# The second attention: queries and keys mapped to each head's 64 dimensions, two heads side by side in 64-row tiles

**Profile.** How to read it: one execution, slowest core, us unless ns; L and a number is a source line. 1 busy time by engine, 2 the same in 40 slices (tenths; PEclk the granted TensorE clock), 3 DMA queues, 4 the chain that set the end, 5 groups by cost and what they waited for, 6 DMA issues and landing times. The chain is left out here.

```text
span 2519.6 us, 65288 instructions
## 1 busy us (share of the span) xinstructions
PE 2304.2 (91%) x20661; PEld 1967.9 (78%) x20661; DVE 1719.8 (68%) x4309; ACT 1469.0 (58%) x4173; POOL 766.7 (30%) x877
## 2 busy tenths in 40 slices
PE   2999998899979999999999999999999999898807
PEld 1777776788868888888888888888888888775407
DVE  6888886588856666666666666666666666577896
ACT  2666666423326666666666666666666666546965
POOL 2777774000003333333333333333333333250000
PEclk9999999599989999999999999999999999999958
DMA  3110000000000000000000000000000000000004
GB/s 90 45 39 12 14 14 3 1 1 0 0 3 4 6 5 5 5 4 5 5 5 5 4 4 5 5 5 4 4 5 5 5 5 3 5 0 1 0 0 134
DMA packets 54341, 29.26 MB, mean 12 GB/s; under 512 B 12385, under 2 KB 51938, under 8 KB 54290
## 3 DMA queue, kind: packets, MB, share of 16 engines
q1 hardware_dynamic: 54000, 28.55, 4.2%
q10 hardware_dynamic: 290, 0.07, 0.0%
HBM read 20.21 MB, written 8.39 MB: 11 GB/s over the span
## 5 line engine op out<-in xcount | busy, mean ns | idle before, releaser
L1239 POOL TENSOR_TENSOR a_probs<-a_probs,a_rden 128x410 f32<-128x410 f32 x512 | 445.2, 870 | 991.9 <-DVE a_rden L1261 991.9
L1343 ACT ACTIVATE a_probs<-bank,a_negmax 128x205 f32<-128x205 f32 x1024 | 434.2, 431 | 430.4 <-DVE a_negmax L1255 428.9
L1296 DVE TENSOR_TENSOR a_g_lo<-bank,a_g_hi 128x512 fp32r<-128x512 f32 x256 | 177.0, 692 | 304.1 <-ACT a_g_hi L1371 242.4
L1255 DVE TENSOR_REDUCE a_negmax<-bank 128x2 f32<-128x410 f32 x512 | 296.8, 580 | 64.6 <-PE bank L50 64.0
L48 PE MATMUL bank<-a_kv_hi,a_g_hi 128*128 128x206 f32 x1024 | 303.6, 297 | 4.6 <-DVE a_g_lo L1296 2.4
L1427 PE MATMUL bank<-ident,a_probs 128*128 128x128 f32 (+1 forms) x2048 | 307.7, 272 | 0.0
L1459 PE MATMUL bank<-a_kv,wq_wk 128*128 128x128 f32 x2048 | 298.1, 289 | 0.8 <-DVE a_kv L1284 0.8
L1459 PEld LDWEIGHTS bank<-a_kv,wq_wk 128*128 128x128 f32 x2048 | 249.4, 192 | 44.3 <-issue 43.2
L50 PE MATMUL bank<-a_kv_hi,a_g_lo 128*128 128x206 f32 x1024 | 282.1, 276 | 0.0
L49 PE MATMUL bank<-a_kv_lo,a_g_hi 128*128 128x206 f32 x1024 | 281.7, 275 | 0.0
L1440 PE MATMUL bank<-a_turned_probs,a_v 128*64 128x128 f32 (+1 forms) x4096 | 281.4, 278 | 0.0
(11 more groups left out here) (293 smaller groups left out, 4854.2 us busy)
## 6 DMA issues: line engine op xcount, KB each, us to landing
a_ctx<-in_ctx SPq DMA_DIRECT2D x128, 38.5 KB
x_parked<-x SPq DMA_DIRECT2D x64, 64.0 KB, 1.6
x<-x_parked SPq DMA_DIRECT2D x16, 256.0 KB, 2.9
out_x<-x SPq DMA_DIRECT2D x16, 256.0 KB, 2.3
a_mask<-in_mask SPq DMA_DIRECT2D x16, 154.0 KB, 2.5
gate_up_raw<-in_gate_up SPq DMA_DIRECT2D x1, 768.0 KB, 5.0
wq_by_dim<-in_wq SPq DMA_DIRECT2D x1, 512.0 KB, 6.1
wk_by_dim<-in_wk SPq DMA_DIRECT2D x1, 512.0 KB, 5.8
```

Of the source, the lines that this page charges most:

```text
L1239: nc.gpsimd.tensor_tensor(probs[:, s % 4, :, :], probs[:, s % 4, :, :], rden[:, 2 * s:2 * s + 2].unsqueeze(2).to_broadcast([P, 2, J]), ALU ...
L1255: nc.vector.tensor_reduce(negmax[:, 2 * s:2 * s + 2], SCORES[s % 2][:, :].rearrange("p (h j) -> p h j", h=2)[:, :, 0:J], AX.X, ALU.max, ne ...
L1296: nc.vector.tensor_tensor(g_lo[:, 512 * c:512 * c + 512], GB[:, :], g_hi[:, 512 * c:512 * c + 512].bitcast(F32), ALU.subtract).then_inc(g_ ...
L1343: e = nc.scalar.activation(probs[:, s % 4, i, :], SCORES[s % 2][:, 256 * i:256 * i + J], ACT.Exp, bias=negmax[:, h:h + 1], accum_out=den[: ...
```

**Old kernel.**

| what | value |
|---|---|
| time, median of 3 runs | 2526.09 us (2524.15 to 2526.18) |
| the profiled execution's own time; its span | 2521.42 us; 2519.6 us |
| PE, DVE, ACT, POOL busy, share of the span | 91%, 68%, 58%, 30% |
| one high part of four query products (ACT, line 1371) | 593 ns, 256 in all |
| one low part of them (DVE, line 1296) | 692 ns, 256 in all |
| maxima of two heads (DVE, line 1255) | 580 ns, 512 in all |
| exponential of one head (ACT, line 1343) and its sum read out | 431 ns and 200 ns, 1024 each |
| division of two heads' probabilities (POOL, line 1239) | 870 ns, 512 in all |

**Reference program.**

```python
heads, dim_head = 16, 64
x = layer_norm(x, ln_m_g, ln_m_b)          # the context, 77 rows
lat = layer_norm(latents, ln_l_g, ln_l_b)  # the layer's input, 128 rows
q = lat @ Wq                               # 128 -> 16 * 64
kv = concatenate([x, lat], axis=1) @ Wkv   # 128 -> 2 * 16 * 64
k, v = split(kv, 2, axis=-1)
dots = einsum('bhid,bhjd->bhij', q, k) * dim_head ** -0.5
out = einsum('bhij,bhjd->bhid', softmax(dots, axis=-1), v)
return out @ Wout
```

**Modification.** The weights of queries and keys are kept apart: per batch, 8 query products give two heads' 64 dimensions each (on the upper and the lower 64 partitions), and 8 key products (each in three parts) do the same for the 206 columns of keys. The scores of a pair of heads are then products over 64 rows, the even head's in the upper and the odd head's in the lower row tile of TensorE, into two banks. The high and low parts of queries and keys are both made on ScalarE and VectorE. The batch has four steps of four heads; each step's key products are issued in the step before. Query products, key products and the turned rows share one PSUM bank (`GB`), the turned probabilities have one bank where they had two, the scores four where they had two, and the values are kept once and not twice. The setup turns the two weights round where it multiplied them.

```diff
@@ -166,7 +166,7 @@
             (T["router"], dram["router"]), (T["router_bias"], dram["router_bias"].partition_broadcast(P)),
             (raw["gu"], dram["gate_up"].rearrange("c (s j h) -> c s j h", s=2, j=6)),
             (T["down"], dram["down"].rearrange("(j h) c -> h j c", h=P)),
-            (raw["wq"], dram["wq"].rearrange("(h d) c -> d h c", d=64)), (raw["wk"], dram["wk"].rearrange("(h d) c -> d h c", d=64)),
+            (raw["wq"], dram["wq"].rearrange("(j d) c -> d j c", d=P)), (raw["wk"], dram["wk"].rearrange("(j d) c -> d j c", d=P)),
             (raw["wv"], dram["wv"]), (T["w_out1"], dram["w_out1"].rearrange("(j d) c -> d j c", d=P)), (T["ln_cols"], dram["ln_cols"])]
 
 
...
-            for k in range(4):
-                act.wait_ge(qk_done, k + 1)
-                nc.scalar.activation(T["m"][:, 4 * k:4 * k + 4, :], bank[k][:, :].rearrange("p (h c) -> p h c", h=4), ACT.Copy, scale=64 ** -0.5).then_inc(qk_kept, 1)
+            for k in range(2):
+                act.wait_ge(qk_turned, k + 1)
+                nc.scalar.copy(T["wk"][0][:, 4 * k:4 * k + 4, :], bank[k][:, :].rearrange("p (j c) -> p j c", j=4)).then_inc(wk_hi, 1)
+            for k in range(2):
+                act.wait_ge(qk_turned, k + 3)
+                nc.scalar.activation(T["wq"][:, 4 * k:4 * k + 4, :], bank[2 + k][:, :].rearrange("p (j c) -> p j c", j=4), ACT.Copy, scale=64 ** -0.5)
 
         @block.tensor
         def _(pe):
             pe.wait_ge(loaded, 16 * count)
-            for h in range(16):
-                mm = pe.matmul(bank[h // 4][:, (h % 4) * P:(h % 4 + 1) * P], raw["wq"][:, h, :], raw["wk"][:, h, :], start=True, stop=True)
-                if h % 4 == 3:
-                    mm.then_inc(qk_done, 1)
+            for k in range(4):
+                w = raw[("wk", "wq")[k // 2]]
+                for i in range(4):
+                    mm = pe.transpose(bank[k][:, i * P:(i + 1) * P], w[:, 4 * (k % 2) + i, :], T["ident"][:, :])
+                mm.then_inc(qk_turned, 1)
 
...
-        TURN, GB, VB, SCORES, PT, NUM = bank[0], bank[1], bank[2], bank[3:5], bank[5:7], bank[7]
-        BY_ACT = (1, 4, 6)
+        GB, VB, PT, NUM, SCORES = bank[0], bank[1], bank[2], bank[3], (bank[4:6], bank[6:8])
+        Y = NUM[:, 0:P]
+        BY_ACT = (3, 6, 7)
...
+            def low_keys(n, d):
+                dve.wait_ge(k_hi_ready, 4 * n + d + 1)
+                wait(dve, scores_done, 4 * n + d - 3)
+                nc.vector.tensor_tensor(k_lo[:, 2 * d:2 * d + 2, :], two(GB)[:, :, 0:W],
+                                        k_hi[:, 2 * d:2 * d + 2, :].bitcast(F32), ALU.subtract).then_inc(k_lo_ready, 1)
...
             def step(late, n, t, p):
                 q = 1 - p
-                for s in range(8):
-                    lagging(late, n, s, 1, invert)
-                    if s % 2 and s < 7 and n is not None:
-                        low_queries(n, (s + 1) // 2)
-                    if s == 7 and t is not None:
+                for d in range(4):
+                    if d == 1 and n is not None:
+                        low_queries(n, 1)
+                    if d == 3 and t is not None:
                         low_queries(t, 0)
+                    if d == 2 and t is not None:
+                        scale_rows(t, q)
+                    if d == 2 and late is not None:
+                        add(late)
                     if n is not None:
-                        keep_max(n, s)
-                    if (s - 3) % 8 not in BY_ACT:
-                        lagging(late, n, s, 3, keep_probs)
-                    if s == 0 and t is not None:
+                        keep_max(n, d)
+                    m, s = (late, 6) if d == 0 else (n, 2 * d - 2)
+                    if m is not None and s not in BY_ACT:
+                        keep_probs(m, s)
+                    if d < 3 and n is not None:
+                        low_keys(n, d + 1)
+                    if d == 3 and t is not None:
+                        low_keys(t, 0)
+                    if n is not None:
+                        invert(n, 2 * d)
+                    if m is not None and s + 1 not in BY_ACT:
+                        keep_probs(m, s + 1)
+                    if d == 0 and t is not None:
                         normal_rows(t, q)
-                    if s == 2 and t is not None:
-                        scale_rows(t, q)
-                    if s == 4 and t is not None:
+                    if d == 2 and t is not None:
                         low_rows(t, q)
-                    if s == 7 and late is not None:
-                        add(late)
+                    if n is not None:
+                        invert(n, 2 * d + 1)
+                    if d == 2 and late is not None:
+                        statistics(late)
...
+            def high_keys(n, d):
+                act.wait_ge(k_done, 4 * n + d + 1)
+                wait(act, scores_done, 4 * n + d - 3)
+                nc.scalar.copy(k_hi[:, 2 * d:2 * d + 2, :], two(GB)[:, :, 0:W]).then_inc(k_hi_ready, 1)
...
             def step(late, n, t, p):
                 q = 1 - p
-                for s in range(8):
-                    if s % 2 and s < 7 and n is not None:
-                        high_queries(n, (s + 1) // 2)
-                    if s == 7 and t is not None:
+                for d in range(4):
+                    if d == 1 and n is not None:
+                        high_queries(n, 1)
+                    if d == 3 and t is not None:
                         high_queries(t, 0)
-                    if s == 0 and late is not None:
-                        keep_values(late, 3, q)
-                    if s % 2 == 0 and s and n is not None:
-                        keep_values(n, s // 2 - 1, p)
+                    if d == 0 and late is not None:
+                        keep_values(late, 3)
+                    if d and n is not None:
+                        keep_values(n, d - 1)
+                    m, s = (late, 6) if d == 0 else (n, 2 * d - 2)
+                    if m is not None and s in BY_ACT:
+                        keep_probs(m, s)
+                    if d == 2 and t is not None:
+                        high_rows(t, q)
+                    if d < 3 and n is not None:
+                        high_keys(n, d + 1)
+                    if d == 3 and t is not None:
+                        high_keys(t, 0)
                     if n is not None:
-                        exponential(n, s)
-                    if (s - 3) % 8 in BY_ACT:
-                        lagging(late, n, s, 3, keep_probs)
-                    if s == 3 and t is not None:
-                        high_rows(t, q)
-                    if s in (0, 4) and late is not None:
-                        keep_outputs(late, s // 4)
+                        exponential(n, 2 * d)
+                    if d == 1 and late is not None:
+                        keep_outputs(late, 1)
+                    if d == 3 and n is not None:
+                        keep_outputs(n, 0)
+                    if n is not None:
+                        exponential(n, 2 * d + 1)
+                    if m is not None and s + 1 in BY_ACT:
+                        keep_probs(m, s + 1)
...
-            def scores(n, s, p):
-
-                pe.wait_ge(g_lo_ready, 4 * n + s // 2 + 1)
-                if s == 0:
-                    pe.wait_ge(kv_lo_ready, n + 1)
-                wait(pe, exp_done, 8 * n + s - 1)
+            def scores(n, d):
+
+                pe.wait_ge(q_lo_ready, 2 * n + d // 2 + 1)
+                pe.wait_ge(k_lo_ready, 4 * n + d + 1)
+                wait(pe, exp_done, 8 * n + 2 * d - 2)
                 for i in range(2):
-                    h = slice((2 * s + i) * P, (2 * s + i + 1) * P)
-                    mm = three_products(pe, SCORES[s % 2][:, 256 * i:256 * i + J + 1], (g_hi[:, h], g_lo[:, h]),
-                                        (kv_hi[:, p, :], kv_lo[:, p, :]), True, True)
+                    for a, b in ((q_hi, k_hi), (q_hi, k_lo), (q_lo, k_hi)):
+                        for e in range(2):
+                            rows = slice(64 * e, 64 * e + 64)
+                            mm = pe.matmul(two(SCORES[d % 2][e])[:, i, 0:W], a[rows, 2 * d + i, :], b[rows, 2 * d + i, :],
+                                           start=(a is q_hi and b is k_hi), stop=(a is q_lo))
                 mm.then_inc(scores_done, 1)
 
             def turn_probs(m, s):
 
                 pe.wait_ge(scaled, 8 * m + s + 1)
-                if s >= 2:
-                    kept(pe, m, s - 2)
+                if s:
+                    kept(pe, m, s - 1)
                 else:
-                    kept(pe, m - 1, s + 6)
+                    kept(pe, m - 1, 7)
...
             def queries(n, c, p):
                 if c == 0:
                     pe.wait_ge(kv_ready, 2 * n + 2)
-                wait(pe, g_lo_ready, 4 * n + c)
+                wait(pe, k_lo_ready, 4 * n + 2 * c)
                 for i in range(4):
```

(205 more changed lines are left out.)

10 lines of the change are left out of this document (5 added, 5 removed).

**Predicted.** TensorE alone was taken to bound the second attention; 1.8 + 2.8 - 2.9 = 1.7 us less a batch, 109 us over 64 batches, less 32 us of waits, gave 2448 us, range 2408 to 2500.

**Effect.** Faster: a run takes 0.73% less time than it did.

The changed kernel takes 2506.81 us in the median of 4 runs (2504.37 to 2507.71), beside 2526.14 us for the kernel before (four runs, one more than in the table above) on the same chip: a ratio of 0.9927, 95% interval 0.9915 to 0.994. It is faster by 19.3 us, 0.30 us for each of the 64 batches, where about 78 us was forecast.

What follows compares the result with a forecast made beforehand.

Steps and rivals of the forecast that it cites:

- half of the query products removed: Second attention, TensorE: two groups of four query products fewer, at 0.91 us each, save 1.8 us a batch.
- scores in row tiles: Second attention, TensorE: score products paired in two row tiles fall from eight times 0.72 to four times 0.75 us, saving 2.8 us.
- key products added: Second attention, TensorE: eight key products in three parts, 24 instructions of 206 columns, add 2.9 us a batch.
- waits for the shared bank: Second attention: one bank, copied by ScalarE then VectorE before each reuse, loses 0.5 us a batch, 32 us in all.
- Row tiles run side by side: Score products: two row tiles work at once, as four 308-column products in the first attention start within 0.15 us.
- The way to the other side: Key groups: high and low parts queue behind exponentials, TensorE waits 0.7 us at each of four; about 2596 us; slower, chance 0.12.

**Why the prediction was wrong: right way, a quarter of the size.**

**The main cause: changes of TensorE's tile shape, which the prediction did not count.** The kernel before changed the shape eight times a batch, into the 64-column tiles of the weighing and out again, four times. The changed kernel does it sixteen times, since the scores now stand in 64-row tiles, with whole-row products on both sides of them, and the weighing is again enclosed by whole-row products. A change costs 0.138 us: with a small product over 64 rows added in the middle of each of the four key groups of a batch the kernel took 2606.7 us, with the same product over 128 rows 2535.8 us, and the 70.9 us between them are eight changes in each of 64 batches. Eight more changes are exactly what the change brings with it, so about 71 us at this price that the forecast of 78 us left out. The measured gain, 19.3 us, fell short by 59 us; the difference is what other blocks gave, below. Taking the changes away shows it from the other side: with the scores made over whole rows, in as many products of 206 columns as there were pairs, the kernel took 2462.2 us, 44.6 us less than the 2506.8 us of the change. Its blocks without the waits were 0.34 us shorter in each of the four steps of a batch (behind query products: queries 0.98 to 0.81 us, scores 0.85 to 0.74 us, the transposes after them 0.41 to 0.36 us), 88 us in all, and longer waits for the shared bank took about 44 us of it.

The Trainium skill, in "TensorEngine Tiling (Array Packing)", section "Key Properties", says that changing the tiling mode, as opposed to the tile, drains the engine. The runs here fit that: pairs that alternate between the upper and the lower tile start every 0.11 us, and only a change of the shape costs more. The price, which the section does not give, is 0.138 us a change in the runs with the small added product.

Point by point, each term of the forecast sum beside what the starts in the timelines show for one batch (means over more than 50 batches):

| term, us a batch | forecast | measured |
|---|---|---|
| half of the query products removed | -1.8 | 3 x 0.91 and 0.99 to 2 x 0.98: -1.8 |
| scores in row tiles | 8 x 0.72 to 4 x 0.75: -2.8 | 8 x 0.72 to 4 x 0.85: -2.4 |
| key products added | +2.9 | 4 x 0.84: +3.4 |
| waits for the shared bank | +0.5 | 0.37 + 0.21: +0.6 |
| all of it | -1.2 | -0.30 by the times |

- *Row tiles run side by side.* Right: a pair of score products starts every 0.11 us, the pace of one whole-row product. This was read from the first attention's four tiles, whose products followed one another in the same shape. (Four products of 308 columns in 0.15 us is less than one would take by the pace of 206 columns, 0.16 to 0.18 us, and not hardly more, as the prediction has it; nothing hangs on it.) What entering and leaving that shape costs stood in the rows on either side of those, which the prediction did not look at. In the kernel before, a string of four takes 0.15 us inside (261.90 to 262.05), but 0.24 us behind the change into the tiles (261.66 to 261.90) and 0.24 us ahead of the change out of them (262.05 to 262.29). The medians over all 64 such groups are 0.14, 0.24 and 0.25 us; TensorE had also been idle ahead of the way in, but not ahead of the way out:

```profile
261.66 0.41 PE L675 MATMUL bank<-a_k_by_head_hi,a_q_hi 32*128 32x308 f32 x4 [0.23 <-ACT a_probs L623]
...
262.29 0.72 PE L678 MATMUL bank<-a_mask_bias,identb 128*128 128x308 bf16 x4
```

The kernel before shows it in the second attention too: its four transposes took 0.36 us ahead of another whole-row product (1506.31 to 1506.67) and 0.53 us ahead of the weighing (1503.10 to 1503.63):

```profile
1503.63 1.10 PE L1440 MATMUL bank<-a_turned_probs,a_v 128*64 128x128 f32 x16
...
1506.67 0.48 PE L48 MATMUL bank<-wv_hi,a_kv_hi 128*128 128x512 f32 x1
```

- *Scores fall to 0.75 us a step, keys cost 0.7 to 0.74 us a group.* These are the terms that failed. They were priced by the inside of a string, without its two ends: the blocks measured 0.85 and 0.84 us. The queries too now end in a change (0.98 us for four, where they take 0.81 us when the scores behind them are over whole rows).
- *The waits, estimated at 0.5 us a batch and as worst around the step that projects the output.* Right in size, though the estimate had no sum behind it, so that its nearness is partly luck: 0.37 us and 0.21 us in front of the two key groups that follow query products (0.78 and 0.62 us of transposes, where 0.41 us is the pace), 37 us over 64 batches, against 32 us forecast. The place was half right: the smaller wait stands in the step that projects, the larger in front of the next batch's first key group. They were not the cause of the shortfall. But they are the next limit: with whole-row scores they grew to about 1.26 us a batch (1.07 and 0.91 us from transposes to keys, where 0.36 us is the pace), and giving queries and turned rows a bank of their own took another 37.9 us, to 2424.2 us.
- *The way to the other side*, high and low parts queueing behind the exponentials at every key group, did not happen: in the changed kernel the two key groups that do not follow query products start without any wait.

The rows of the table add up to -0.2 and not to the -0.30 us that 19.3 us in 64 batches are. The rest lies in blocks that the prediction left alone: the transposes no longer stand in front of the weighing (8 x 0.41 us without their waits, where they took 4 x 0.36 and 4 x 0.53 us, so -0.3 us), and the projection now ends in a change to row tiles (1.92 us for 1.71, +0.2 us); the values, which are products of parts like the scores, make up what is left (3.2 us for 3.3). With the roundings this is the whole change: in the two traces a batch takes 22.04 us where it took 22.37. No run took these other blocks apart. The runs with whole-row scores change the scores' weight loads as well, half as many, so their 44.6 us is not the price of the mode alone; the two runs with the small added product differ in that product's rows alone and tell it cleanly. The lower price of a change there, 0.28 us for two against 0.34 us a step around the scores, is not explained by a run: loads and the products on either side both differ.

**What to carry to other kernels.**

When products are packed into row or column tiles, count the changes of tile shape in the order of the work and price each (0.14 to 0.17 us here, more than the 0.11 us of one product of 206 columns); a short block pays it at both ends, so that packing a string of six products of 0.11 us into tiles gains less than its inside promises. Price a block from its first start to the next block's first start, between the neighbours that it will have, and not by the pace inside it. And when TensorE is relieved, look for the next wait on a single bank: half of what it gains can go there (44 of 88 us here).

**What the runs showed of the hardware that was not expected.**

- The 0.138 us a change was measured for a change into row tiles and back, between whole-row products of 206 columns; the gap shows ahead of the small product in the row tile, ahead of the product after it, and once more behind that one (0.20 to 0.21 us each where 0.11 us is the pace). The loading of the weights shows it too (PEld is TensorE's weight load): with the small product over 64 rows its load begins 0.29 us after the one before it and together with the product itself (1506.18), with the same product over 128 rows 0.11 us after the one before it and 0.10 us ahead of the product (1502.28, the product at 1502.38). So at a change the next weights were not loaded ahead. First the run with 64 rows, then that with 128:

```profile
1506.18 0.18 PEld L1529 LDWEIGHTS bank<-wk_lo,wk_hi 64*128 64x128 f32 x1
```

```profile
1502.28 0.19 PEld L1529 LDWEIGHTS bank<-wk_lo,wk_hi 128*128 128x128 f32 x1
```

- A small product is not only its own length: the 32-column product over all rows, added in each key group, cost 29.0 us in 256 places, 0.113 us each. The timeline shows 0.04 us for itself, and the product after it holding the next one back by 0.19 us instead of 0.11 us. The weight loads around it begin 0.11 us apart as if it were a product of full width (1502.17, 1502.28, 1502.39, 1502.51), which is about what it cost; that the load's turn is what it pays for was not tested.
- The normalising of a batch's rows on VectorE (SBUF to SBUF) took 335 ns on average in 200 us of the kernel before and 971 ns in the same stretch of the kernel after. Its shape is the same. In the timeline it now begins while GpSimd divides the probabilities, where it began after GpSimd's end before. First the kernel before, then the kernel after:

```profile
1515.54 0.87 POOL L1239 TENSOR_TENSOR a_probs<-a_probs,a_rden 128x410 f32<-128x410 f32 x1 [3.72 <-DVE a_rden L1261]
...
1516.54 0.34 DVE L1272 TENSOR_SCALAR a_xn<-x,x_mean,x_rstd 128x128 f32 x1
```

```profile
1511.02 0.87 POOL L1252 TENSOR_TENSOR a_probs<-a_probs,a_rden 128x410 f32<-128x410 f32 x1 [2.22 <-DVE a_rden L1275]
...
1511.05 0.92 DVE L1286 TENSOR_SCALAR a_xn<-x,x_mean,x_rstd 128x128 f32 x1
```

The Trainium skill, in "SBUF — State Buffer", section "Who interferes with whom", says that such a VectorE instruction can contend with GpSimd for a shared pair of ports, and that whichever is issued first holds them for its whole length while the other waits. The two timelines fit the contention: it began 0.03 us after the division and ended 0.08 us after it. But in every other batch of the kernel after it begins 0.07 us before the division, takes 1.02 us, and still ends 0.08 us after it, so the order in which the two begin in the profile does not tell which one waits:

```profile
1532.92 1.02 DVE L1286 TENSOR_SCALAR a_xn<-x,x_mean,x_rstd 128x128 f32 x1
1532.99 0.87 POOL L1252 TENSOR_TENSOR a_probs<-a_probs,a_rden 128x410 f32<-128x410 f32 x1 [2.15 <-DVE a_rden L1275]
```

Another VectorE instruction went the other way with the new order: the low part of the normalised rows (two inputs in SBUF) began 0.35 us into a division in the kernel before and took 743 ns, and took 374 ns in the kernel after, outside the divisions. No run here moved the one against the other alone, and what it is worth in the time of the kernel was not measured.
